# A macaron layer on one core: contraction rows staged in a DRAM scratch and loaded with two large DMAs, the maxima with one, and the second pass issued ahead of the first

**Trace summary.** The page is one execution under the profiler, slowest core; times in us unless marked ns, Lnnn a source line. Parts: engine busy times, 40 slices in busy tenths (PEclk is TensorE's granted clock), DMA queues, the critical chain, the costliest instruction groups (busy, mean ns, idle before and its releaser), DMA issues.

```text
span 818.8 us, 10087 instructions
## 1 busy us (share of the span) xinstructions
PE 747.5 (91%) x4048; PEld 556.0 (68%) x4048; DVE 336.7 (41%) x540; ACT 204.5 (25%) x298; POOL 236.6 (29%) x210
## 2 busy tenths in 40 slices
PE   3999999999999899828888798869999999999998
PEld 3788888888888788414434364434888888888886
DVE  6422211322255888824666446562632211132111
ACT  4422100121111111104545425556322120012200
POOL 5475520265462111000011000120345541055500
PEclk9999999999999999757999899998999999999999
DMA  6122200032123005740544553310012210012011
GB/s 237 39 86 71 90 26 1 0 103 65 60 70 129 1 13 73 105 67 2 81 73 70 85 80 47 43 37 32 0 39 78 78 64 14 1 65 64 14 42 61
DMA packets 16766, 47.18 MB, mean 58 GB/s; under 512 B 3600, under 2 KB 4112, under 8 KB 14992
## 3 DMA queue, kind: packets, MB, share of 16 engines
q1 hardware_dynamic: 16720, 46.54, 24.2%
HBM read 31.59 MB, written 2.75 MB: 42 GB/s over the span
## 4 chain that ended last, share of the span: by engine, by line
PE 76%; SPq 9%; DMA 6%; ACT 4%; issue 2%; POOL 1%; DVE 1%; ACTq 0%
PE ps L919 21%; PE ps L921 21%; PE ps L920 21%; SPq L366 5%; DMA q_rows<-max_rows 5%; PE ps L1175 3%; ACT probs L585 3%; SPq L381 2%; PE ps L1152 2%; PE ps L1113 2%; PE ps L1139 2%; PE ps L936 1%; PE ps L1098 1%; DMA x<-x_in 1%; PE ps L1105 1%
## 5 line engine op out<-in xcount | busy, mean ns | idle before, releaser
L919 PE MATMUL ps<-xt_hi,gu_hi 128*128 128x512 f32 x448 | 175.4, 392 | 0.2 <-issue 0.2
L921 PE MATMUL ps<-xt_lo,gu_hi 128*128 128x512 f32 x448 | 174.4, 389 | 0.0
L920 PE MATMUL ps<-xt_hi,gu_lo 128*128 128x512 f32 x448 | 174.3, 389 | 0.0
L752 DVE TENSOR_TENSOR act_f<-ps,silu_g 128x512 f32<-128x512 f32 x56 | 38.8, 692 | 223.6 <-PE ps L921 134.1
L465 POOL TENSOR_TENSOR act_lo<-act_f,act_hi 128x512 fp32r<-128x512 f32 x56 | 72.2, 1290 | 193.0 <-ACT act_hi L543 192.9
L457 POOL TENSOR_TENSOR gu_lo<-raw,gu_hi 128x1024 fp32r<-128x1024 f32 x28 | 70.0, 2501 | 143.9 <-ACT gu_hi L517 105.8
L585 ACT ACTIVATE probs<-ps 128x1024 f32<-128x1024 f32 x80 | 81.8, 1023 | 107.7 <-PE ps L1152 107.7
L533 ACT ACTIVATE silu_g<-ps 128x512 f32<-128x512 f32 x56 | 33.5, 599 | 298.9 <-PE ps L921 298.9
L919 PEld LDWEIGHTS ps<-xt_hi,gu_hi 128*128 128x128 f32 x448 | 84.1, 188 | 18.0 <-issue 1.1
L921 PEld LDWEIGHTS ps<-xt_lo,gu_hi 128*128 128x128 f32 x448 | 84.1, 188 | 17.5
L920 PEld LDWEIGHTS ps<-xt_hi,gu_lo 128*128 128x128 f32 x448 | 84.1, 188 | 17.2
(11 more groups left out here) (96 smaller groups left out, 908.2 us busy)
## 6 DMA issues: line engine op xcount, KB each, us to landing
raw<-w_gu SPq DMA_DIRECT2D x28, 512.0 KB, 3.2
raw<-w_down SPq DMA_DIRECT2D x28, 256.0 KB, 2.7
q_rows<-qt_hi SPq DMA_DIRECT2D x32, 128.0 KB
k_rows<-kt_hi SPq DMA_DIRECT2D x32, 128.0 KB
raw<-w_qkv SPq DMA_DIRECT2D x6, 512.0 KB, 3.2
x<-x_in SPq DMA_DIRECT2D x8, 256.0 KB, 7.4
q_rows<-qt_lo SPq DMA_DIRECT2D x16, 128.0 KB
k_rows<-kt_lo SPq DMA_DIRECT2D x16, 128.0 KB
```

The costliest lines, as they stand in the source:

```text
L752: nc.vector.tensor_tensor(act_fs[f][:, n % 2, :], ps[:, 2 + n % 2, :], silu_gs[f][:, n % 2, :], ALU.mult).then_inc(act_f_ready, 1)
L919: nc.tensor.matmul(dst, w[0], v[0], start=first, stop=False)
L920: nc.tensor.matmul(dst, w[1], v[0], start=False, stop=False)
L921: return nc.tensor.matmul(dst, w[0], v[1], start=False, stop=last)
```

**Old kernel.**

- median of three runs: 819.38 us (818.47 to 820.82)
- the profiled execution: time, span: 820.55 us, 818.8 us
- mean granted TensorE clock: 0.962
- TensorE busy: 747.5 us (91%)
- VectorE, ScalarE, GpSimd busy: 336.7, 204.5, 236.6 us
- chain that ended last, by engine: PE 76%, SyncE's queue 9%, DMA 6%, ACT 4%
- SyncE's issues of row loads (L366) and of maxima (L381) in that chain: 5%, 2%
- exponentials (L585): 80, busy 81.8 us, 107.7 us idle before them

**Reference program.**

```python
x = x + 0.5 * ffn(layernorm(x))        # RMS norm, silu(g) * u, inner width 1792
x = x + attention(layernorm(x))
x = x + 0.5 * ffn(layernorm(x))        # the same weights

# attention: 32 heads of 16
qkv = clip(x @ w_qkv.T, -8, 8); q, k, v = split(qkv)
q, k = layernorm(q) * q_w + q_b, layernorm(k) * k_w + k_b      # over all 512
scores = q @ k.T * 16 ** -0.5 + slope[head] * (k_pos - q_pos)  # causal
out = (softmax(scores) @ v) @ w_out.T
```

**Change tried.** The turned q and k parts, already in the order of the weights, are stored to a DRAM scratch in which each row of dimension has four parts (high, low, high or high, high, low, and constants). The constants are copied into it at the kernel's start. A load of the ring is then two DMAs of 128 partitions, and a head's rows are 64 with zero rows among them. The maxima of a group go with one DMA. In a unit TensorE issues pass B straight behind mask B and ahead of pass A, and the products with v, the copy of the output and the copy of the maxima move to other units.

```diff
 VW = HD + 1
 
 
+
 PARTS = 3
-SCORE_ROWS = PARTS * HD + 4
-SHIFTED_ROWS = SCORE_ROWS + 2
-HALF = 64
+HALF = 4 * HD
+MAX_ROWS = (3, 35)
 
 
 
...
         o_t = place("o_t", [P, S], F32, 129 * KB)
         max_rows = place("max_rows", [32, 2, P], F32, 131 * KB)
 
-        con_q_rows = nc.dram_tensor("con_q_rows", con_q.shape, F32, kind="Internal").ap()
-        con_k_rows = nc.dram_tensor("con_k_rows", con_k.shape, F32, kind="Internal").ap()
+
+        row_store = [nc.dram_tensor(f"{n}_row_store", [B, P, PARTS + 1, KC * S], F32, kind="Internal").ap() for n in "qk"]
 
         ps = persistent.enter_context(nc.psum_tensor("ps", [P, 8, 512], F32))
         EXPB, PV, TB = 4, 6, 7
...
         qk_hi_ready = sem("qk_hi_ready")
         qk_lo_ready = sem("qk_lo_ready")
         vones_ready = sem("vones_ready")
+        rows_stored = [sem(f"rows_stored{b}") for b in range(B)]
         rows_loaded = [sem(f"rows_loaded{n}") for n in range(RING)]
         a_filled = sem("a_filled")
         a_emptied = sem("a_emptied")
...
 
             return unit_bank(unit_no["Y", b, t]) if b == 0 else 4 + t % 2
 
-        def rows(tiles, G, j, s, count):
-
-            return tiles[(G // 2) % RING][HALF * s:HALF * s + count, 2 * (G % 2) + j, :]
+        def rows(tiles, G, j, s):
+
+            return tiles[(G // 2) % RING][HALF * s:HALF * s + HALF, 2 * (G % 2) + j, :]
 
         def piece_source(p):
             kind, _, c = p
...
                 source, size = piece_source(pieces[n])
                 sp.dma_start(raw[:, n % RAW, 0:size], source).then_inc(raw_loaded[n % RAW], 16)
 
+            def store_rows(b, which):
+
+                sp.wait_ge(qk_lo_ready, TILES * (b + 1))
+                for j, part in which:
+                    low = part == (1, 2)[j]
+                    source = (qkt_lo if low else qkt_hi)[b][j]
+                    sp.dma_start(row_store[j][b, :, part, :],
+                                 source.bitcast(F32).rearrange("p c n -> p (c n)")).then_inc(rows_stored[b], 16)
+
             def load_rows(e):
 
                 b, d, slot = e // 4, e % 4, e % RING
-                sp.wait_ge(qk_lo_ready, TILES * (b + 1))
-                if e == 0:
-                    sp.wait_ge(con_copied, 16 * 2)
-                elif e < RING:
+                sp.wait_ge(rows_stored[b], 16 * 2 * PARTS)
+                sp.wait_ge(con_copied, 16 * 2 * B)
+                if 1 <= e < RING:
                     sp.wait_ge(qkv_done, 3 * TILES)
-                else:
+                elif e >= RING:
                     sp.wait_ge(b_filled, NU * (2 * (e - RING) + 2))
-                for s in range(2):
-                    for tiles, j, order in ((q_rows, 0, (0, 1, 0)), (k_rows, 1, (0, 0, 1))):
-                        for part in range(PARTS):
-                            source = (qkt_hi, qkt_lo)[order[part]][b][j]
-                            sp.dma_start(tiles[slot][HALF * s + HD * part:HALF * s + HD * part + HD, :, :].bitcast(F32),
-                                         source[2 * d + s:P:8, :, :].bitcast(F32)).then_inc(rows_loaded[slot], 16)
-                    at = HALF * s + PARTS * HD
-                    sp.dma_start(q_rows[slot][at:at + 4, :, :].bitcast(F32),
-                                 con_q_rows[d, s]).then_inc(rows_loaded[slot], 16)
-                    sp.dma_start(k_rows[slot][at:at + 6, :, :].bitcast(F32),
-                                 con_k_rows[d, s]).then_inc(rows_loaded[slot], 16)
+                for tiles, store in ((q_rows, row_store[0]), (k_rows, row_store[1])):
+                    sp.dma_start(tiles[slot].bitcast(F32).rearrange("p c n -> p (c n)"),
+                                 store[b, 32 * d:32 * d + 32].rearrange("m r n -> (m r) n")).then_inc(rows_loaded[slot], 16)
 
             def load_max(G):
 
                 sp.wait_ge(max_taken, G + 1)
-                for s in range(2):
-                    for part in range(2):
-                        row = HALF * s + SCORE_ROWS + part
-                        first = 2 * QT * (2 * s + part)
-                        sp.dma_start(q_rows[(G // 2) % RING][row:row + 1, 2 * (G % 2):2 * (G % 2) + 2, :].bitcast(F32),
-                                     max_rows[first:first + 2 * QT, G % 2, :]).then_inc(max_loaded[G % 2], 16)
+                sp.dma_start(q_rows[(G // 2) % RING][MAX_ROWS[0]:P:32, 2 * (G % 2):2 * (G % 2) + 2, :].bitcast(F32),
+                             max_rows[:, G % 2, :]).then_inc(max_loaded[G % 2], 16)
 
             for t in range(TILES):
                 sp.dma_start(x[:, t, :], x_in[t * P:(t + 1) * P, :]).then_inc(x_loaded[t], 16)
...
                 if 1 <= t <= RAW:
                     source, n = piece_source(pieces[t - 1])
                     sp.dma_start(raw[:, t - 1, 0:n], source).then_inc(raw_loaded[t - 1], 16)
-            sp.dma_start(con_q_rows, con_q).then_inc(con_copied, 16)
-            sp.dma_start(con_k_rows, con_k).then_inc(con_copied, 16)
+            for b in range(B):
+                for j, con in enumerate((con_q, con_k)):
+                    sp.dma_start(row_store[j][b, :, PARTS, :], con).then_inc(con_copied, 16)
             for n in range(RAW, piece_no[QKV_PIECES[-1]] + 1):
                 load_piece(n)
             sp.wait_ge(x_updated, FFN_UPDATES)
...
                 sp.dma_start(wb[:, j, :], row.broadcast_to([P, D])).then_inc(wb_loaded, 16)
             for p in WO_PIECES + next_pieces[:1]:
                 load_piece(piece_no[p])
-            for e in range(RING):
-                load_rows(e)
+            by_use = [(j, part) for part in range(PARTS) for j in range(2)]
+            store_rows(0, by_use)
+            load_rows(0)
+            load_rows(1)
             for s in range(1, NG + 1):
                 load_max(s - 1)
-                if s >= 4 and s % 2 == 0 and s // 2 + 1 < LOADS:
+                if s < 6 and s % 2:
+                    store_rows(1, by_use[s - 1:s + 1])
+                if s % 2 == 0 and s // 2 + 1 < LOADS:
                     load_rows(s // 2 + 1)
                 if s in (8, 9):
                     load_piece(piece_no[next_pieces[s - 7]])
...
                 act.wait_ge(max_turned, G + 1)
                 if G >= 2:
 
-                    act.wait_ge(max_loaded[G % 2], 16 * 4 * (G // 2))
+                    act.wait_ge(max_loaded[G % 2], 16 * (G // 2))
                 nc.scalar.activation(max_rows[:, G % 2, :], ps[0:32, TB, 0:P], ACT.Copy).then_inc(max_taken, 1)
 
             def take_output(G):
...
 
             for s in STEPS:
                 for i in range(NU):
-                    if i == 1 and 0 <= s - 1 < NG:
+                    if i == 1 and 0 <= s - 3 < NG:
+                        take_output(s - 3)
+                    if i == 2 and 0 <= s - 1 < NG:
                         take_max_rows(s - 1)
                     if 0 <= s - 2 < NG:
                         exp(s - 2, i)
-                    if i == 1 and 0 <= s - 3 < NG:
-                        take_output(s - 3)
                     if (s, i) in NEXT_HIGH_AT:
                         split_high(next_pieces[NEXT_HIGH_AT[s, i]])
                     if (s, i) == (NG, 1):
...
                     if i == 3 and 0 <= s - 3 < NG:
                         normalise_output(s - 3)
                     if (s, i) in WO_HIGH_AT:
+                        dve.wait_ge(rows_stored[0], 16 * 2 * PARTS)
                         split_high(WO_PIECES[WO_HIGH_AT[s, i]])
                     if (s, i) == (NG, 0):
                         for t in range(3):
...
                 m = unit_no["A", G, n]
                 if G % 2 == 0 and n == 0:
                     e = G // 2
-                    pe.wait_ge(rows_loaded[e % RING], 16 * 16 * (e // RING + 1))
+                    pe.wait_ge(rows_loaded[e % RING], 16 * 2 * (e // RING + 1))
                 for qt, j, col in MAX_UNITS[n]:
                     width = P * (qt + 1)
                     for s in range(2):
                         last = nc.tensor.matmul(ps[:, unit_bank(m) + s, col:col + width],
-                                                rows(q_rows, G, j, s, SCORE_ROWS)[:, qt * P:(qt + 1) * P],
-                                                rows(k_rows, G, j, s, SCORE_ROWS)[:, 0:width],
+                                                rows(q_rows, G, j, s)[:, qt * P:(qt + 1) * P],
+                                                rows(k_rows, G, j, s)[:, 0:width],
                                                 start=False, stop=True, skip_group_check=True,
                                                 tile_position=(HALF * s, 0))
                 last.then_inc(a_filled, 1)
 
             def pass_b(G, n):
                 if n == 0:
-                    pe.wait_ge(max_loaded[G % 2], 16 * 4 * (G // 2 + 1))
+                    pe.wait_ge(max_loaded[G % 2], 16 * (G // 2 + 1))
                 for kc, j, col in EXP_UNITS[n]:
                     width = S - kc * P
                     for s in range(2):
```

(39 more changed lines are left out.)

**Outcome.** Faster: a run takes 4.3% less time than it did.

| | before | after |
|---|---|---|
| median, measured side by side | 820.1 us (818.47 to 822.48) | 784.39 us (783.43 to 785.62) |
| span of the profiled execution | 818.8 us | 781.6 us |
| mean granted TensorE clock | 0.962 | 0.987 |
| bytes moved by DMA | 47.18 MB | 66.17 MB |

The ratio is 0.9566, 95% interval 0.9543 to 0.959: 36 us faster, though 19 MB more are moved.

What follows compares the result with a forecast made beforehand. The attention stage was taken as bound by its second pass's late start and its loop, where TensorE idles waiting for the exponential: 819.4 - 13 - 17 - 4 + 1 = 786 us, 774 to 806 in 8 of 10 cases.

Steps and rivals of the forecast that it cites:

- The start of the second pass: Attention stage: rows land at about 335, so the second pass starts near 351 instead of 364.42; 13 us gained.
- one DMA for the maxima: Start of the attention stage: with one short queue, it lets the second pass start near 351; part of the 13 us.
- Pass B ahead of pass A: Attention loop: exponential runs under pass A and the next mask; about 1.2 us in each of fourteen slots, 17 us gained.
- Waits for rows: Attention loop: TensorE's waits for rows, 5.1 us in all, largely go; 4 us gained.
- The loss of 1 us at the kernel's start: Constants of 4 MB copied ahead of weight pieces at kernel start, and a later max turn in a slot; 1 us lost.
- The way to the other side: Attention start: stores at 134 GB/s, second pass 18 us later, order gives only 8 us; 829 us; chance of slower 0.04.

**Why the time came out as forecast, and where the sum was wrong inside.**

The forecast was 786 us, from three gains of 13, 17 and 4 us and a loss of 1; 784.39 us were measured. The total was right, the parts were not: two gains were put too low, one nearly twice too high and one loss did not show, and that this cancels to within 2 us is luck.

The steps below use three words. Pass A gives the row maxima of a group of heads, pass B the scores less these maxima, two slots later; between them the maxima go into the rows by DMA. A slot is one turn of TensorE's loop, with five units, in which pass B of one group runs beside pass A of a later one. A load brings the contraction rows of two groups into one of the three tiles of a ring.

**The main cause.** The transfers of the contraction rows gave 27.3 of the 37.0 us between 821.4 us, the kernel before beside these experiments, and 784.4 (measured side by side it was 35.7): with the new transfers alone, in the old order of TensorE's issue, the kernel took 794.1 us. They have two parts. Moving the third load of the ring behind the first two groups' maxima, with nothing else changed, gave 806.2 us, 15.2 less (11.6 to 18.6 by the interval). The form of the transfers gives the other 12.1 (794.1 against 806.2, both with the early start). In that form what matters is where in SBUF a DMA writes. The changed kernel with its loads cut into 16 DMAs of 128 KB, each to 16 neighbouring partitions, took 819.2 us at 115 to 117 GB/s; with the same DMAs to partitions eight apart it took 784.1. The kernel before wrote its rows to 16 neighbours too, at 134 GB/s. So the number of DMAs and their size are ruled out as the cause here, and a source in SBUF isn't needed for it. One thing changed beside the partitions: the DMAs to neighbours read 128 KB of DRAM in one piece, the others rows that lie apart. No run separates the two, but two figures speak for the partitions: the kernel before read from SBUF and was as slow, and a weight piece of 512 KB, read from DRAM in one piece into 128 partitions, landed 3.3 us after its issue, above 150 GB/s.

The runs agree in kind: 115 to 117 GB/s were measured, a little above the page's figure, and the same DMAs with a step of eight partitions moved 173 to 192 GB/s.

**The start of the second pass, 13 us forecast, 16.5 found.** The argument was that six stores and a load, 8.4 MB, at an estimated 300 GB/s would be done when TensorE needs them, and that the maxima would then meet a short queue. That holds: stores ran at 351 GB/s, pass A began at 334.04 us where it was 334.77, pass B at 347.15 instead of 364.42. Of this, 1 to 3 us may belong to that one execution: with the maxima in four DMAs, or the loads in 16 DMAs with a step of eight or over all partitions, pass B began at 349.44, 348.56 and 350.08, with a granted clock of 0.58 to 0.70 between 334 and 348 us where it was 0.82 here. The clock behind the wait adds little: the first full slot took 14.87 us at 0.56, but without such a wait, with the new transfers in the old order, it still took 14.17 us at 0.61 (12.79 us at 0.66 after the whole change). What the forecast credited beside the short queue, one DMA for the maxima, is worth nothing measurable: with four the kernel took 784.9 us. And the start did not need the scratch: with the third load's place alone changed the second pass began at 349.66.

**Pass B ahead of pass A, 17 us forecast, 9.7 found.** This step failed. It said that the exponential would run under pass A and the next mask, so that a slot nears TensorE's own 9.6 to 10 us, 1.2 less in each of 14. A full slot went from 10.93 to 10.48 us: 0.45. Between the profiles without and with the new order, both on the new transfers (spans 792.3 and 781.6 us), only 4.9 us lie in the slots behind the first full one, where the forecast had its 17; the rest lies at the two ends of the stage, where the granted clock differed too (0.61 and 0.66 in the first full slot, 0.78 and 0.87 in the last stretch). TensorE's timeline of the changed kernel in one slot shows why it was so little:

```profile
372.34 0.28 PE L1116 MATMUL ps<-ident_bf,mask 128*128 128x128 bf16 x2
372.55 0.50 PE L1155 MATMUL ps<-q_rows,k_rows 64*128 64x512 f32 x2
372.89 0.40 PE L1142 MATMUL ps<-k_rows,q_rows 64*128 64x512 f32 x2
373.22 0.39 PE L1116 MATMUL ps<-mask,ident_bf 128*128 128x256 bf16 x2
374.17 0.39 PE L1116 MATMUL ps<-ident_bf,mask 128*128 128x256 bf16 x2 [0.56 <-ACT probs L587]
...
378.89 0.39 PE L1116 MATMUL ps<-ident_bf,mask 128*128 128x256 bf16 x2 [0.56 <-ACT probs L587]
```

Behind pass B come only pass A and mask A, about 0.33 us apart each, against 1.02 us of exponential. Only units that also hold a product with v cover it; the products stand in units 0, 2 and 4, so units 1 and 3 end in a wait of 0.56 us for the exponential. TensorE is busy 9.35 of 10.48 us. The forecast took the mean load of a slot and spread it over units that do not carry the same load.

It also gave the order a worth of its own, and that is false: on the old transfers the new order alone made the kernel slower, 824.6 against 821.4 us. Pass B stood first and TensorE waited 15.58 us for the first maxima, where it had been 13.55, and then four times more for 2.9 to 4.5 us, with no pass A ahead of it to fill part of the wait: 30.5 us in all, against 15.0 for maxima and 5.1 for rows before. Even with the third load moved, the order cost 7.8 us on the old transfers (814.0 against 806.2).

**Waits for rows, 4 us forecast, about 12 found.** This term was sized too low. The 5.1 us of waits of pass A in the page were taken as all there was. A late load also holds the maxima behind it in the queue. In the kernel before, the slots with loads took 11.3 to 14.6 us, where quiet ones took 10.9; the form of the transfers was worth 12.1 us, which includes all that such a slot loses. One of the long slots, 13.13 us, ran at a granted clock of 1.00 throughout, so there it is the wait; in others (11.94 and 14.62 us) the clock was 0.86 and 0.87. What the clock adds in all, the runs do not separate.

**The loss of 1 us at the kernel's start** did not show. Copying 4 MB of constants instead of 0.64 left the attention stage's first matmul at 334.04 us, 0.7 earlier than before, within what executions differ by (333.2 to 335.8 us in the kernels where it does not wait long for rows). The other reason for that loss, the maxima turned later in a slot, has no run of its own.

**The way to the other side** was that the transfers would still run at 134 GB/s, for 829 us. It did not come for the new stores and loads, but the danger was real: cut to 16 neighbouring partitions, the loads ran at 117 GB/s and the gain was gone.

One thing stays open: the last two groups, with no pass A beside them, took 16.20 us before and 12.67 after from one's first exponential to the other's, at granted clocks of 0.79 and 0.87, but 14.45 at 0.79 in the kernel that differs only in four DMAs for the maxima. So some of the tail's difference is not the change's doing.

**What to carry to other kernels.**

- Look at GB/s beside the DMA share: engines that are busy all the time at a third of the rate that other transfers reach may be held by where the transfer goes. Here the partitions written are what made the difference: spread each DMA's partitions over SBUF, in one wide DMA or with a stride, before cutting down the number of DMAs.
- In one in-order queue, a small transfer that the next step waits for belongs ahead of bulk that is needed slots later; that one move gave 15 us here (12 to 19 by the interval).
- Reordering a loop for a shorter chain takes the filler away from other waits. Cost it unit by unit, with what each unit really holds, and try it on the transfers it will run with: the same order was 9.7 us faster or 3.2 us slower here.

**What the runs showed of the hardware that was not expected.**

- Sixteen DMAs of 128 KB to 16 neighbouring partitions each moved 115 to 117 GB/s from DRAM, with a DMA share of 0.88 to 1.04; to partitions eight apart 173 to 192 GB/s at 0.57 to 0.66, near the 208 that the issues allow.
- Stores of 1 MB from 128 partitions to DRAM moved 351 GB/s, so that the detour over DRAM, 6.3 MB out once a batch and four loads of 2.1 MB at 291 GB/s, takes an estimated 47 us, no more than four direct loads of 1.7 MB at 134 GB/s (51 us).
- An issue on SyncE took 0.42 us for a DMA to 16 neighbouring partitions and 0.59 us for one with a stride of eight, at the same size.
